# Cross-attention kernel: the row-maximum guard in 64-row halves beside the scores, x in two buffers, the output added on VectorE, keys computed earlier

**Profiler page.** One profiled execution on the slowest core, in us unless ns is written; L12 is line 12 of the kernel. 1 busy time (PEld: TensorE's weight loads), 2 busy tenths in 40 slices (PEclk: granted clock), 3 DMA queues, 4 the chain that ended last, 5 costly groups with the idle time before them and its releaser, 6 DMA issues. The chain is left out here.

```text
span 1897.9 us, 23786 instructions
## 1 busy us (share of the span) xinstructions
PE 1814.7 (96%) x8720; PEld 1444.8 (76%) x8720; DVE 1326.9 (70%) x1944; ACT 1153.2 (61%) x1735; POOL 954.9 (50%) x732
## 2 busy tenths in 40 slices
PE   6789999999999999999999999987999999999999
PEld 5567777777777777777777777765778878878877
DVE  5677677677676676776776766556778768868855
ACT  4376676776776766767767767663544544544542
POOL 2246666656666566666566665661233332332322
PEclk9899999999999999999999999998999999999999
DMA  8700101311201311011132011032111211211101
GB/s 274 245 23 7 61 28 47 94 51 39 67 17 51 97 32 61 28 42 64 41 82 67 18 50 45 7 128 89 45 45 45 89 45 45 88 46 45 67 23 45
DMA packets 88580, 117.88 MB, mean 62 GB/s; under 512 B 24336, under 2 KB 37008, under 8 KB 88464
## 3 DMA queue, kind: packets, MB, share of 16 engines
q1 hardware_dynamic: 83856, 107.97, 17.6%
q10 hardware_dynamic: 4608, 8.39, 1.2%
HBM read 74.40 MB, written 41.94 MB: 61 GB/s over the span
## 5 line engine op out<-in xcount | busy, mean ns | idle before, releaser
L752 POOL TENSOR_TENSOR e_l<-e,e_h 128x512 fp32r<-128x512 f32 x256 | 343.7, 1365 | 420.4 <-ACT e_h L685 420.4
L814 DVE TENSOR_REDUCE nmax<-pg 128x8 fp32r<-128x1024 f32 x128 | 156.4, 1222 | 235.7 <-PE pg L559 235.5
L49 PE MATMUL pq<-x_h,wq_h 128*128 128x512 f32 x512 | 213.6, 417 | 22.3 <-DVE x_l L803 22.3
L49 PE MATMUL py<-wo_h,o_h 128*128 128x512 f32 x500 | 202.7, 405 | 4.9 <-POOL o_l L756 4.9
L50 PE MATMUL pq<-x_l,wq_h 128*128 128x512 f32 x512 | 200.7, 392 | 0.0
L51 PE MATMUL pq<-x_h,wq_l 128*128 128x512 f32 x512 | 200.2, 391 | 0.0
L50 PE MATMUL py<-wo_l,o_h 128*128 128x512 f32 x500 | 198.1, 396 | 0.0
L51 PE MATMUL py<-wo_h,o_l 128*128 128x512 f32 x500 | 198.1, 396 | 0.0
L756 POOL TENSOR_TENSOR o_l<-o,o_h 128x512 fp32r<-128x512 f32 x128 | 166.0, 1297 | 22.3 <-ACT o_h L701 22.3
L769 POOL TENSOR_TENSOR xr<-stage,xr 128x512 f32<-128x512 f32 x124 | 159.9, 1289 | 20.4 <-ACT stage L707 20.4
L49 PEld LDWEIGHTS pq<-x_h,wq_h 128*128 128x128 f32 x512 | 96.3, 188 | 84.9 <-issue 65.3
(11 more groups left out here) (199 smaller groups left out, 4800.2 us busy)
## 6 DMA issues: line engine op xcount, KB each, us to landing
rows<-in_x_dram SPq DMA_DIRECT2D x16, 1024.0 KB, 6.0
xr<-in_x_dram SPq DMA_DIRECT2D x64, 256.0 KB, 2.9
x_scratch<-xr SPq DMA_DIRECT2D x64, 256.0 KB, 2.0
out_dram<-res SPq DMA_DIRECT2D x15, 1024.0 KB, 5.1
x<-x_scratch SPq DMA_DIRECT2D x12, 1024.0 KB, 7.4
rows<-x_scratch SPq DMA_DIRECT2D x4, 1024.0 KB, 8.1
wraw<-in_L_xattn_Wk_dram SPq DMA_DIRECT2D x2, 1024.0 KB, 9.2
wraw<-in_L_xattn_Wv_dram SPq DMA_DIRECT2D x2, 1024.0 KB, 8.2
```

Source lines behind the costliest of these rows:

```text
L49: nc.tensor.matmul(out, w_h, x_h, start=first, stop=False)
L752: nc.gpsimd.tensor_tensor(e_l[:, h, :], e32[:, h, :], e_h[:, h, :], ALU.subtract).then_inc(el_done, 1)
L814: nc.vector.tensor_reduce(nmax[:, :, at:at + DH + 1:DH], pg[:, :, :].rearrange("p i (j h k) -> p (i j) h k", j=TT // 2, h=2), axis=AX.X, o ...
```

**Old kernel.**

| | before |
|---|---|
| time, median of 3 runs (lowest to highest) | 1901.71 us (1900.65 to 1902.24) |
| the profiled execution's own time | 1899.66 us |
| its span | 1897.9 us |
| busy PE / PEld / DVE / ACT / POOL | 1814.7 / 1444.8 / 1326.9 / 1153.2 / 954.9 us |
| mean granted TensorE clock | 0.991 |

**Reference program.**

```python
# xattn(q_in, ctx): HEADS, QSIZE = 16, 64
qw = (q_in @ Wq + bq).reshape(B, M, HEADS, QSIZE)      # kw, vw likewise from ctx
a = einsum('bmhd,bnhd->bhmn', qw, kw) / sqrt(QSIZE)
a = softmax(where(key_mask, a, -inf), axis=-1)
o = einsum('bhmn,bnhd->bmhd', a, vw).reshape(B, M, HEADS * QSIZE)
return o @ Wo + bo

# ffn(x): x_prev is x shifted by one token
xr, xk = mu_r * x + (1 - mu_r) * x_prev, mu_k * x + (1 - mu_k) * x_prev
return sigmoid(xr @ W_r.T) * (square(relu(xk @ W_k.T)) @ W_v.T)

x = x + xattn(layernorm(x), ctx)
x = x + ffn(layernorm(x))
```

**Patch.** The guard leaves `kg` and multiplies, for each 128 tokens, the two heads' 64-row halves of query and keys by themselves: eight products of 64 rows and 128 columns where there were four of 128 rows and 256 columns; it stands right behind the scores and serves pair s+2. `kg` with its loads and zeroing is dropped; `x_h` and `x_l` have two buffers, and the transposes of the next x are spread over the steps with p == 3 and p == 4 and go to the banks of the scores. The output's addition to x moves from a ScalarE copy plus a GpSimd addition to one VectorE addition that reads PSUM. In a step the output comes ahead of the query. In part 1 the bias of the keys is loaded first, and the weight split and the first tile's normalisation that stood ahead of the key results come between or behind them.

```diff
+                act.dma_start(bk_col[:, :], d["bk"].rearrange("(c p) -> p c", p=P), allow_slow_non_contiguous=True).then_inc(bk_in, 16)
...
                 weight_hi(1)
-                rsqrt_seed(act, 0)
-                weight_hi(2)
-                for j in range(TT):
-                    normalise(act, 0, j)
-                act.wait_ge(small_in, 48)
+                act.wait_ge(bk_in, 16)
                 for c in range(PAIRS):
                     act.wait_ge(k_mm, c + 1)
                     if c >= 4:
...
-                    if c in (1, 4, 6):
-                        weight_hi({1: 3, 4: 4, 6: 5}[c])
+                    if c in (0, 2, 5, 7):
+                        weight_hi({0: 2, 2: 3, 5: 4, 7: 5}[c])
+                    if c == 3:
+                        rsqrt_seed(act, 0)
+                    if c in (4, 6):
+                        normalise(act, 0, c - 4)
+                        normalise(act, 0, c - 3)
...
-                statistics(dve, 0)
                 weight_lo(1)
-                rstd_newton(dve, 0)
-                weight_lo(2)
-                dve.wait_ge(small_in, 48)
+                dve.wait_ge(bk_in, 16)
                 for c in range(PAIRS):
...
+                    if c in (0, 2, 5, 7):
+                        weight_lo({0: 2, 2: 3, 5: 4, 7: 5}[c])
+                    if c == 1:
+                        statistics(dve, 0)
+                    if c == 3:
+                        rstd_newton(dve, 0)
...
+        def both_types(name, name_r, shape):
+
+            at = -(-nc.sbuf_base // 32) * 32
+            return sb(name, shape), nc.alloc_sbuf_tensor_at(name_r, shape, F32R, offset=at)
...
-        kg = in_wraw("kg", 0, [P, PAIRS, 2, KEYS])
...
-        x_h, x_l = in_wraw("x_h", 1, [P, DC, TOK]), in_wraw("x_l", 2, [P, DC, TOK])
+        x_h = in_wraw("x_h", 0, [P, 2, DC, TOK])
+        x_l = [in_wraw("x_l0", 2, [P, DC, TOK]), sb("x_l1", [P, DC, TOK], F32R)]
...
-        e32, e_h, e_l = sb("e32", [P, 2, TOK]), sb("e_h", [P, 2, TOK], F32R), sb("e_l", [P, 2, TOK], F32R)
...
+        e32, e_l = both_types("e32", "e_l", [P, 2, TOK])
...
+        o32, o_l = both_types("o32", "o_l", [P, PAIRS, TOK])
...
-        stage = sb("stage", [P, 2, 512])
...
-        x_banks = [pg[:, 0, :], pg[:, 1, :], pq[:, :], py[:, :]]
+        x_banks = [psc[:, c % 2, :] for c in range(DC)]
...
+        def x_chunks(s):
+
+            T, p = place(s)
+            return {3: (0, 1), 4: (2, 3)}.get(p, ()) if 0 <= T < TILES - 1 else ()
...
                 def guard(u):
                     n, p = place(u)
                     if opens_batch(p, n):
-                        pe.wait_ge(kg_in[p // (PAIRS // 2)], 16 * KG * (n // TPB + 1))
-                    if u == 0:
-                        pe.wait_ge(kg_set, 1)
-                    else:
+                        pe.wait_ge(k_in[p // (PAIRS // 2)], 16 * KK * (n // TPB + 1))
+                    if u:
                         pe.wait_ge(max_done, u)
                     pe.wait_ge(qh_done, u + 1)
                     for j in range(TT):
-                        last = nc.tensor.matmul(pg[:, j // 2, j % 2 * 256:j % 2 * 256 + 256], q_h[:, u % QRING, j * P:(j + 1) * P],
-                                                kg[:, p, :, :].rearrange("p h k -> p (h k)"), start=True, stop=True)
+                        w = slice(j * P, (j + 1) * P)
+                        for h in range(2):
+                            r = slice(h * DH, (h + 1) * DH)
+                            last = nc.tensor.matmul(pg[:, h, w], q_h[r, u % QRING, w], k_h[r, p, :], start=True, stop=True)
                     last.then_inc(g_mm, 1)
...
                 def scores(s):
                     T, p = place(s)
+                    if x_chunks(s - 1):
+                        pe.wait_ge(xl_done, DC * (place(s - 1)[0] + 1) + x_chunks(s - 1)[-1] + 1)
                     if s % GROUP == 0:
                         pe.wait_ge(maxt_done, s // GROUP + 1)
-                    if opens_batch(p, T):
-                        pe.wait_ge(k_in[p // (PAIRS // 2)], 16 * KK * (T // TPB + 1))
                     if s:
                         pe.wait_ge(exp_done, s)
...
                 for s in range(-AHEAD, UNITS + OUT_LAG - TT):
                     T, p = place(s)
-                    turn = p == PAIRS - AHEAD - 1 and 0 <= T < TILES - 1
...
                     if 0 <= s < UNITS:
                         scores(s)
+                    u = s + AHEAD - 1
+                    if 0 <= u < UNITS:
+                        before = maxima_group(s - 1)
+                        if before is not None:
+                            pe.wait_ge(maxt_done, before + 1)
+                        guard(u)
+                    i = output_at(s)
+                    if i is not None:
+                        if i:
+                            pe.wait_ge(x1_done, i)
+                        output(i, py[:, :])
+                    for c in x_chunks(s):
+                        pe.wait_ge(exp_done, s + 1)
+                        transposes(T + 1, c)
                     if s + AHEAD < UNITS:
                         query(s + AHEAD)
                     g = maxima_group(s)
                     if g is not None:
                         max_transpose(g)
-                    if turn:
-                        pe.wait_ge(max_done, s + AHEAD)
-                        transposes(T + 1, 0)
-                        transposes(T + 1, 1)
-                    i = output_at(s)
-                    if i is not None:
-                        if i:
-                            pe.wait_ge(y_read, i)
-                        if i % PAIRS == 0 and i:
-                            pe.wait_ge(xl_done, DC * (i // PAIRS + 1))
-                        output(i, py[:, :])
-                    if turn:
-                        pe.wait_ge(ql_done, s + AHEAD + 1)
-                        transposes(T + 1, 2)
                     if 0 <= s < UNITS:
                         values(s)
-                    if turn:
-                        if i is not None:
-                            pe.wait_ge(y_read, i + 1)
-                        transposes(T + 1, 3)
-                    if s + AHEAD < UNITS:
-                        if g is not None:
-                            pe.wait_ge(maxt_done, g + 1)
-                        if turn:
-                            pe.wait_ge(xl_done, DC * (T + 1) + 2)
-                        guard(s + AHEAD)
-                pe.wait_ge(y_read, UNITS - TT)
+                pe.wait_ge(x1_done, UNITS - TT)
                 pe.wait_ge(ql_done, UNITS)
                 pe.wait_ge(exp_done, UNITS)
...
                 def o_hi(s):
                     act.wait_ge(o_done, s + 1)
-                    if s >= PAIRS:
-                        act.wait_ge(y_mm, (s - PAIRS) // TT * TT + TT)
-                    nc.scalar.activation(o_h[:, s % PAIRS, :], o32[:, :], ACT.Identity).then_inc(oh_done, 1)
...
-                def y_copy(i):
...
-                    nc.scalar.activation(stage[:, i % 2, :], py[:, :], ACT.Identity).then_inc(y_read, 1)
+                    nc.scalar.activation(o_h[:, s % PAIRS, :], o32[:, s % PAIRS, :], ACT.Identity).then_inc(oh_done, 1)
...
                 for s in range(-AHEAD, UNITS + OUT_LAG - TT):
                     T, p = place(s)
-                    turn = p == PAIRS - AHEAD - 1 and 0 <= T < TILES - 1
+                    if 0 <= s - 1 < UNITS:
+                        sum_inverse_seed(s - 1)
                     if 0 <= s < UNITS:
                         exponentials(s)
+                    for c in x_chunks(s):
+                        x_hi(T + 1, c)
+                    if 0 <= s - 1 < UNITS:
+                        o_hi(s - 1)
+                    if 0 <= T < TILES - 1:
+                        if p == 0:
+                            rsqrt_seed(act, T + 1)
+                        if p in (1, 2):
+                            normalise(act, T + 1, 2 * p - 2)
+                            normalise(act, T + 1, 2 * p - 1)
                     if s + AHEAD < UNITS:
                         q_hi(s + AHEAD)
                     g = maxima_group(s)
                     if g is not None:
                         max_hi(g)
-                    if turn:
-                        x_hi(T + 1, 0)
-                        x_hi(T + 1, 1)
-                    if 0 <= s - 1 < UNITS:
-                        o_hi(s - 1)
...
-                    i = output_at(s)
-                    if i is not None:
-                        y_copy(i)
-                    if turn:
-                        x_hi(T + 1, 2)
-                    if 0 <= s < UNITS:
-                        sum_inverse_seed(s)
-                    if turn:
...
-                def residual(i):
...
-                    nc.gpsimd.tensor_tensor(xr[:, j, :], stage[:, i % 2, :], xr[:, j, :], ALU.add).then_inc(x1_done, 1)
...
-                    nc.vector.tensor_reduce(nmax[:, :, at:at + DH + 1:DH], pg[:, :, :].rearrange("p i (j h k) -> p (i j) h k", j=TT // 2, h=2),
```

(179 more changed lines are left out.)

**After the run.** Run time went down by 1.4%.

The changed kernel takes 1875.44 us (median of 4 runs, 1870.97 to 1877.18) against 1901.72 us; the ratio is 0.9859, 95% interval 0.984 to 0.9878. That is 26 us less where 45 were forecast. The profiled execution took 1876.57 us, its span is 1874.8 us, PE is busy for 1812.8 us and DVE for 1354.8 us; the mean granted clock is 0.986.

The account below looks back on a forecast made before the run. TensorE was taken to bound the attention part. The guard's 17 us, 21 us of waits (30 saved against 9 new) and 7 us from part 1 sum to 45 us, so 1857 us, range 1836 to 1889 us.

Parts of the forecast that it names:

- the stall at the tile turns: Each tile's first query waits for the low part of the next x, 22.3 us; all but 3.0 goes, 19 us.
- the guard's term: Guard products in each of 128 steps: 64-row halves run side by side, 0.16 us less per step, counted as 17 us.
- the waits for the divided output (5.8 us) and its low part (4.9 us): TensorE's waits for the output: should mostly go, as the divide precedes the maxima and the output's copy leaves ScalarE.
- Part 1: Ahead of attention: the 5.3 us wait for the key results goes, plus some 2 us on slow products behind it; 7 us.
- The new waits: In each step: divide, maxima, maxima transpose and ScalarE's last copy form one chain, VectorE takes the residual; 9 us lost.

**Why the direction and the time were right, and the gain too large.**

The main cause of the outcome is the end of the stall at the tile turns: some 20 of the 26 us. The forecast took 19 us for it, from the 22.3 us that TensorE waited for the low part of the next x, less 3 us at the start. That held: the guard in halves together with two buffers and early transposes in the scores' banks took 1881.26 us, the guard in halves alone 1901.42 us, so the x part is worth 20 us. ScalarE's relief is not needed for it, since that kernel still copies the output there. The banks matter: with the transposes in the guard's banks it took 1896.26 us, because they waited 0.92 us a tile until ScalarE had copied the transposed maxima out of the same bank. The two buffers and the early place were not tried apart.

The step that failed is the guard's term. The forecast gave 17 us, counting four slots at the price of the transposed maxima (0.40 us) against 0.56 us. Alone, the halves gained nothing (1901.42 us against 1901.59 us of the kernel before, ratio 0.9999, 0.999 to 1.0008). Eight products of 64 rows and 128 columns hold TensorE for 0.50 us there, not 0.40: the halves do run side by side, but a pair costs about 0.12 us, not 0.10. And the price of 0.40 us left out that the next product starts 0.28 us later instead of 0.23.

The 0.56 us, on the other side, was not the guard's own price alone. A change between 128-row and 64-row products lengthens two distances between starts, one behind the other. From scores to query in the kernel before:

```profile
602.49 0.39 PE L583 MATMUL psc<-q_l,k_h 64*128 64x512 f32 x2
602.72 0.40 PE L583 MATMUL psc<-nmax_t,pick 64*128 64x512 f32 x2
603.04 0.50 PE L49 MATMUL pq<-x_h,wq_h 128*128 128x512 f32 x1
603.38 0.40 PE L50 MATMUL pq<-x_l,wq_h 128*128 128x512 f32 x1
603.62 0.39 PE L51 MATMUL pq<-x_h,wq_l 128*128 128x512 f32 x1
```

The usual 0.23 us becomes 0.32 and 0.34 us, together 0.20 us more. The Trainium skill (TensorEngine Tiling (Array Packing), Key Properties) says that a change of tiling mode drains TensorE; the trace agrees, at these 0.20 us for one change. There are two changes in a step in all these kernels, so nothing was saved on them. In the kernel before, the other one stood between guard and scores. By the 0.23 us of 512 columns, the guard's four products of 256 columns would take 0.46 us (an estimate), so that some 0.10 us of the 0.56 us belonged to the change.

In the changed kernel, with the guard behind the scores, an ordinary step takes 8.65 to 8.68 us instead of 8.71, some 0.05 us x 112 = 6 us. It comes from that place: when in the kernel with the halves and the x part the guard alone was moved there, the stretch from the last product of the values to the second of the query fell from 2.24 to 2.18 us, as in the changed kernel. That is read from the trace. As a time it is not shown, since that kernel took 1909.2 us: the divide came later there, beside GpSimd's work, and TensorE waited 23.6 us for it.

The second miss is the 10 us for the waits for the divided output (5.8 us) and its low part (4.9 us). These waits lie in the first and last steps and not in the steady ones: between 170 and 1170 us of the kernel before TensorE waited for the low part of x and nothing else. The 4.9 us stayed, and 2.9 us of the 5.8.

Part 1 was forecast at 7 us. Undoing it costs 6.9 us (1882.34 us against 1875.44 us). That the two are so close is in part luck: the executions of these two kernels spread over 10 and 6 us, and in the profiled ones the first scores come 7.4 us earlier by the new part 1, but steps 0 to 7 take 4.0 us longer, at a lower granted clock.

The new waits were forecast at 9 us, for a chain of divide, maxima, maxima transpose and ScalarE's last copy that nearly fills every step. The steady steps show none: the chain fits. The two new waits measured 10.2 us (5.6 us for the exponentials, 4.6 us for the guard's maxima), so the size came out near by luck. All but 2.3 us of it came in the first tile, whose first five steps have no output to work on while the exponentials run: steps 0 to 7 take 7.3 us longer than before. TensorE waits there 5.6 us for the exponentials in two waits, and around them the granted clock falls to its lower level, 1.2 GHz: a mean of 0.81 from 105 to 130 us, which is 9.5 us at half clock (25 us x 0.19 x 2). With the query as cover in the first tile alone, steps 3 and 4 take 17.90 us instead of 23.84 us, and the kernel 1871.04 us. But the waits do not bring the lower clock by themselves: with the old part 1 they were the same, the clock stayed at 1.00, and steps 3 and 4 took 19.83 us. What brings it stays open. The last stretch lost another 3.6 us; it has the other 2.3 us of the new waits, and a mean granted clock of 0.89 over the 130 us behind the start of step 120, where the kernel before has 0.93. Why stays open too.

By the spans, 10.0 us were gained ahead of the first scores and 24.0 us in steps 8 to 119, and 7.3 and 3.6 us were given back in the first steps and the last stretch: 23.1 us. Of the 24.0 us, the x part has 18.5 us: those steps take 1045.74 us with the halves alone and 1027.22 us with the x part in the scores' banks added. The forecast's 45 us had 17 us for the guard, whose halves gained nothing and whose new place some 6 us, and 10 us for waits that lay outside the steady steps.

**What to carry to other kernels.**

Before a wait is counted as removable, look at which steps it lies in: a reordering of the steady steps does not reach waits of the fill and the drain, and can lengthen them, where the work that covers a latency is missing. A stall at a turn goes when the data has both a second buffer and a bank that is free at the early place; with the wrong bank most of it comes back under another name. Products of half the rows halved the work here but not the time (0.50 us instead of 0.56): price them from start-to-start distances, the change between row counts included, and let them stand behind others of the same row count.

**What was not expected of the hardware.**

The divide's one instruction with both inputs in SBUF (128x512, `res<-res,inv`) took 0.69 us on average in the kernel before and in the changed kernel. With the guard moved and the old order on VectorE it took 1.47 us on average, and 1.63 us in the step looked at, where GpSimd's two-input subtraction of the exponentials ran at the same time; the next instruction, which reads one input from PSUM, kept its 0.68 us beside the same GpSimd work. The Trainium skill (VectorE: DVE Perf Modes, Two Vector instructions with no wait between them) says that an instruction with two SBUF inputs reads one through an interface shared with GpSimd; the trace agrees, at 1.63 us against 0.69 us.
